# s transposed by a round trip through HBM and VectorE instead of by TensorE

## The chip, the cores and the metric

The kernel runs on one Trainium2 chip, on all 8 cores of it. Each core works on two of the sixteen images with its own copy of all weights; the cores exchange nothing. The metric is the time on the device in microseconds (us), that of the slowest core. Before the change, three runs gave 311.81, 333.25 and 333.05 us; their median is 333.05 us.

## The reference

For each image, x has 256 channels and 128x128 pixels, in float32:

```
residual = bn_lrelu(w0 . x + b0)            # 256 -> 64 channels, 1x1 convolution
out      = bn_lrelu(w1 . residual + b1)     # 64 -> 64
out      = bn_lrelu(w2 . out + b2)          # 64 -> 64
Vt       = (out + residual) as 64 x 16384, each row divided by (1e-6 + its L1 norm)
mat      = Vt Vt^T                          # 64 x 64
proj     = inv(mat) Vt ;  pf = proj x^T     # 64 x 256
result   = pf^T Vt                          # 256 x 16384
```

where bn_lrelu scales and shifts each channel and then takes v if positive, else 0.1 v. The kernel calls the sum `out + residual` s. It needs s twice: as the moving operand of the output product, with channels on partitions, and for the Gram product `[x ; s] s^T`, which sums over pixels and so needs both x and s with pixels on partitions. "Turning" in this text is that transposition.

## The kernel before

An image is cut into 8 steps of 2048 pixels, so a core has T = 16 steps of 2 MB of x. The work goes in 16 turns, one for each step, and then an end part.

In turn u, TensorE does `conv0(u)` (128 small matmuls), `gram_of(u-2)` in four quarters, `conv2(u-1)`, `conv1(u)`, and at the end of the turn `turn_s(u-1)`: eight 128x128 transposes of s into `out_ps`. VectorE copies the turned s out of PSUM (`evac_s(u-2)`, L520), turns x itself in four pieces of 32x32 blocks (`turn_x(u-1, 0..3)`, L509), and adds s (`add_s(u-1)`, L516). ScalarE does the three leaky activations (`leaky0(u)` L426, `leaky2(u-1)` L440, `leaky1(u)` L433) and the sum of absolute values (`l1_of`, L447). The tile `turned` has two buffers, by the parity of the step.

The Gram matrix of image 0 is whole after turn 9; its 27 inversion steps (`INVERSE`, Newton rounds of two small matmuls and two small VectorE operations each) are spread over `place(0..5)` of turns 10 to 14. In turn 15 the output of image 0 begins: `output(n)` is one product of 4 matmuls, ScalarE or VectorE copies it from PSUM to `out_s`, and every two of them make one store of 1 MB. After turn 15 come the last Gram products, the inversion for image 1 with outputs of image 0 between its steps, and then the outputs of image 1. There are 64 outputs and 32 stores, 33.5 MB.

The order on every engine is written out by hand. SyncE (the SP queue) issues all loads of x and all stores. `load_x(t)` (L202) may go out once `conv0(t-3)` is done and all four pieces of `turn_x(t-3)` are, because `xs` has three slots; it is four DMAs of 512 KB. Nothing else stands in that queue until the stores begin.

Of the kernel before, what the change touches and what calls it, by code (L numbers as in the profile page):

```python
# [6 lines left out]
BF16 = mybir.dt.bfloat16  # L7
# [4 lines left out]
P = 128  # L12
# [32 lines left out]
LOADS = 16 * SPACED  # L45
EARLY = 6
# [3 lines left out]
def projection_kernel(nc, x_steps, xt_steps, w0_t, w12_t, vec_cols, out_steps):  # L50
# [11 lines left out]
    INVERSE_TURN = STEPS + 2  # L62
# [3 lines left out]
    with ExitStack() as ctx:  # L66
# [18 lines left out]
        turned = sb("turned", [P, 2, CHUNKS, GW])  # L85
        r = sb("r", [P, 2, COLS])
        o1 = sb("o1", [P, COLS])
        o2 = sb("o2", [P, COLS])
        s_all = sb("s_all", [P, T, COLS])
        abs_out = sb("abs_out", [P, COLS], BF16)  # L90
# [43 lines left out]
        s_turned = sem("s_turned")  # L134
        s_evac = sem("s_evac")
# [28 lines left out]
        def inverse_at(turn, place):  # L164

            n = (turn - INVERSE_TURN) * PER_TURN + place
            return n if 0 <= n < len(INVERSE) else None
# [17 lines left out]
        def pair_of(n):  # L185
            return (0, 0, 1, 1, 1, 2)[n] if n < EARLY else n % PAIRS

# [4 lines left out]
        assert inverse_at(T - 1, 0) is None  # L192

        @block.sync
        def _(sp):
# [6 lines left out]
            def load_x(t):  # L202
                wait(sp, conv0_done, t - X_SLOTS + 1)
                wait(sp, xt_ready, PIECES * (t - X_SLOTS + 1))
                for k in range(SPACED):
                    spaced_in(t, k).then_inc(x_loaded[t % X_SLOTS], 16)
# [19 lines left out]
        def _(pool):  # L226
# [10 lines left out]
            for b in range(B):  # L237
                pool.wait_ge(rows_summed, b + 1)
                nc.gpsimd.tensor_tensor(e[:], row_sums[:], minus_half[0:K, 0:1], ALU.pow
                                        ).then_inc(rows_rooted, 1)  # L240

        @block.tensor
        def _(pe):
            def conv0(t):
# [3 lines left out]
                wait(pe, o2_ready, t - 1)  # L248
# [22 lines left out]
            def conv2(t):  # L271
                pe.wait_ge(o1_ready, t + 1)
                if t + 1 < T:
                    pe.wait_ge(r_ready, t + 2)
                for h, c in ((0, 0), (1, 1), (0, 1), (1, 0)):
                    own = slice(h * K, (h + 1) * K)
                    mm = nc.tensor.matmul(conv_ps[c * K:(c + 1) * K, 2 + h, :], w12[own, 1],  # L277
# [3 lines left out]
            def turn_s(t):  # L281
                pe.wait_ge(s_ready, t + 1)
                wait(pe, s_evac, t)
                if t == T - 2:
                    pe.wait_ge(out_evac["act"], 2)
                for q in range(PER_HALF):
                    mm = nc.tensor.transpose(out_ps[:, q // 4, (q % 4) * P:(q % 4 + 1) * P],  # L287
                                             s_all[:, t, q * P:(q + 1) * P], ident[:])
                mm.then_inc(s_turned, 1)

            def gram_of(t, qs):
                first, last = t % STEPS == 0, t % STEPS == STEPS - 1
                if qs[0] == 0:
                    pe.wait_ge(s_evac, t + 1)
# [3 lines left out]
                for q in qs:  # L298
                    if q == PER_HALF // 2:
                        pe.wait_ge(xt_ready, PIECES * (t + 1))  # L300
                    for c in range(HALVES):
                        mm = nc.tensor.matmul(gram_ps[c * K:(c + 1) * K, 0:GW],  # L302
                                              turned[:, t % 2, c * PER_HALF + q, C:GW],
                                              turned[:, t % 2, c * PER_HALF + q, :],
                                              start=(first and q == 0), stop=(last and q == PER_HALF - 1))
                if qs[-1] == PER_HALF - 1:
                    mm.then_inc(gram_done, 1)
# [28 lines left out]
            def output(n):  # L336
# [3 lines left out]
                if j % (HALVES * STEPS) == 0 and ct == 0:  # L340
                    pe.wait_ge(proj_ready, HALVES * (b + 1))
                if group_before(n) is None:

                    pe.wait_ge(*((s_evac, T - 2), (o1_ready, T), (o2_ready, T))[pair_of(n)])
                else:
                    pe.wait_ge(out_evac[taken_by(group_before(n))], taken_until(group_before(n)))
                if n == EARLY:
                    pe.wait_ge(s_evac, T)
                pair = bank_pair(n)
                by_quad = s_all[:, first:first + HALVES].rearrange("p h (m i a) -> p i h m a", i=QUADS, a=SIDE)  # L350
# [8 lines left out]
            for turn in range(T):  # L359
                last, old = step_at(turn, 1), step_at(turn, 2)  # L360
# [4 lines left out]

# [315 lines left out]
```

## Time and profile before

| what | us |
|---|---|
| runs | 311.81, 333.25, 333.05 (median 333.05) |
| the profiled execution | 311.81 |
| its span, slowest core (core 4) | 310.0 |
| TensorE matmuls busy | 261.0 (84%) |
| VectorE busy | 159.5 (51%) |
| ScalarE busy | 123.9 (40%) |
| DMA: mean rate over the span | 219 GB/s |

The profile is of one execution, and spans of the cores go from 302.4 to 310.0 us. The execution's own time is its span and 1.81 us around it. Busy time says how long an engine had an instruction in work; which engine sets the end is told by the chain of waits. The page also cuts the span in 40 slices of 7.75 us and gives for each the rate of the DMA engines.

### The profile page before, as it was taken

The page shows a single profiled execution, that of the slowest core. Times are in us where ns is not written, and L with a number is a line of the kernel's source. Part 1 is how long each engine was busy: PE and PEld are TensorE (multiplying, and loading weights), DVE is VectorE, ACT ScalarE, POOL GpSimd, SP SyncE. Part 2 cuts the span into 40 slices and gives each one's busy share as a digit, 9 for nine tenths or more (in the row PEclk, how much of TensorE's full clock was granted, in tenths as well). Part 3 has the DMA queues.
Part 4 walks back from the last instruction along what each step waited for, and adds up shares of the span by engine and source line. Part 5 has one row for each costly group of instructions (what it writes and reads, how often), then busy time and mean ns, then how long its engine had stood idle before and what let it go on. Part 6 is the DMA issues. An engine that isn't in the chain of part 4 may idle for free.

```text
span 310.0 us, 7483 instructions; the slowest of 8 cores (302.4 to 310.0 us)
## 1 busy us (share of the span) xinstructions
PE 261.0 (84%) x3372; PEld 136.0 (44%) x3372; DVE 159.5 (51%) x235; ACT 123.9 (40%) x130; POOL 2.7 (1%) x10
## 2 busy tenths in 40 slices
PE   0366997999999699999998999999999978776660
PEld 0233663654664445656755656444333323222220
DVE  0251754746755726788875778364433323434431
ACT  0134344344245053441451424752576563323331
POOL 0100000000000000000000000000000000000000
PEclk9999999999999999999999999999999999799995
DMA  5999176565574471624726340035499999999996
GB/s 139 315 308 309 61 217 166 164 196 174 177 257 135 156 272 48 230 87 186 231 87 232 122 151 4 15 124 237 169 368 354 341 355 358 351 352 348 349 356 261
DMA packets 22543, 67.92 MB, mean 219 GB/s; under 512 B 1776, under 2 KB 1904, under 8 KB 18416
## 3 DMA queue, kind: packets, MB, share of 16 engines
q1 hardware_dynamic: 22016, 67.12, 63.0%
q8 instruction: 26, 0.43, 0.6%
q10 hardware_dynamic: 496, 0.34, 0.5%
q14 instruction: 5, 0.04, 0.0%
HBM read 33.89 MB, written 33.55 MB: 218 GB/s over the span
## 4 chain that ended last, share of the span: by engine, by line
PE 67%; DMA 20%; DVE 5%; issue 3%; ACT 3%; ACTq 1%; SPq 0%; DVEq 0%
PE gram_ps L302 23%; PE conv_ps L256 19%; DMA out_steps<-out_s 17%; PE out_ps L287 5%; PE conv_ps L277 5%; PE conv_ps L353 4%; PE conv_ps L267 4%; DMA w0T<-w_t 3%; DVE out_s L529 2%; PE out_ps L353 2%; PE inv_ps L322 1%; DVE turned L509 1%; ACT out_s L454 1%; ACT r L426 1%; ACTq L414 1%
## 5 line engine op out<-in xcount | busy, mean ns | idle before, releaser
L302 PE MATMUL gram_ps<-turned 128*64 128x320 f32 x512 | 77.8, 438 | 1.7 <-DVE turned L509 1.7
L256 PE MATMUL conv_ps<-xs,w0T 32*64 32x256 f32 x2048 | 62.5, 386 | 18.2 <-DMA w0T<-w_t 12.8
L509 DVE STREAM_TRANSPOSE turned<-xs 128x1024 f32<-128x1024 f32 x64 | 75.1, 1215 | 4.4 <-DMA xs<-x_steps 4.4
L256 PEld LDWEIGHTS conv_ps<-xs,w0T 32*64 32x64 f32 x2048 | 47.5, 135 | 29.2 <-issue 20.0
L353 PE MATMUL conv_ps<-s_all,proj 64*128 64x512 f32 x168 | 46.4, 644 | 8.7 <-ACT out_s L454 7.2
L302 PEld LDWEIGHTS gram_ps<-turned 128*64 128x64 f32 x512 | 35.4, 137 | 36.6 <-issue 14.9
L426 ACT ACTIVATE r<-conv_ps,bn_bias,bn_scale 128x1024 f32<-128x1024 f32 x16 | 19.3, 1204 | 77.5 <-PE conv_ps L256 77.5
L454 ACT ACTIVATE out_s<-conv_ps 128x1024 f32<-128x1024 f32 x32 | 32.4, 1022 | 32.3 <-DMA out_steps<-out_s 23.8
L516 DVE TENSOR_TENSOR s_all<-r,o 128x1024 f32<-128x1024 f32 x16 | 19.5, 1219 | 38.5 <-ACT o L440 38.5
L440 ACT ACTIVATE o<-conv_ps,bn_bias,bn_scale 128x1024 f32<-128x1024 f32 x16 | 19.3, 1204 | 37.4 <-PE conv_ps L277 37.4
L520 DVE COPY turned<-out_ps 128x1024 f32<-128x1024 f32 x16 | 19.6, 1224 | 22.5 <-PE out_ps L287 22.5
L353 PE MATMUL out_ps<-s_all,proj 64*128 64x512 f32 x88 | 24.3, 628 | 7.1 <-ACT out_s L454 7.1
L353 PEld LDWEIGHTS conv_ps<-s_all,proj 64*128 64x128 f32 x168 | 14.0, 190 | 26.4 <-ACT out_s L454 15.8
L454 ACT ACTIVATE out_s<-out_ps 128x1024 f32<-128x1024 f32 x16 | 16.3, 1022 | 19.2 <-DMA out_steps<-out_s 14.1
L529 DVE COPY out_s<-conv_ps 128x1024 f32<-128x1024 f32 x10 | 12.2, 1224 | 17.4 <-DMA out_steps<-out_s 13.6
L433 ACT ACTIVATE o<-conv_ps,bn_bias,bn_scale 128x1024 f32<-128x1024 f32 x16 | 19.1, 1196 | 1.3 <-PE conv_ps L267 1.3
L287 PE MATMUL out_ps<-ident,s_all 128*128 128x128 f32 x128 | 17.5, 280 | 1.7 <-DVE s_all L516 1.7
L447 ACT ACTIVATE abs_out<-s_all 128x1024 bf16<-128x1024 f32 x16 | 16.9, 1058 | 4.4 <-DVE s_all L516 4.4
L277 PE MATMUL conv_ps<-o,w 64*64 64x512 f32 x128 | 17.4, 615 | 1.4 <-ACT r L426 1.4
L267 PE MATMUL conv_ps<-r,w 64*64 64x512 f32 x128 | 16.7, 591 | 1.5 <-ACT r L426 1.5
L287 PEld LDWEIGHTS out_ps<-ident,s_all 128*128 128x128 f32 x128 | 13.7, 141 | 8.5 <-DVE s_all L516 7.0
L322 PEld LDWEIGHTS inv_ps<-rounds 128*64 128x64 f32 x68 | 7.4, 135 | 18.6 <-DVE rounds L577 9.8
(62 smaller groups left out, 99.2 us busy)
## 6 DMA issues: line engine op xcount, KB each, us to landing
xs<-x_steps SPq DMA_DIRECT2D x64, 512.0 KB, 7.0
out_steps<-out_s SPq DMA_DIRECT2D x32, 1024.0 KB, 7.1
w0T<-w_t ACTq DMA_DIRECT2D x4, 64.0 KB, 8.2
w<-w_t ACTq DMA_DIRECT2D x2, 32.0 KB, 7.1
vecs<-vec_cols ACTq DMA_DIRECT2D x1, 7.5 KB, 7.1
```

The costliest lines, as they stand in the source:

```text
L256: mm = nc.tensor.matmul(conv_ps[c * K:(c + 1) * K, i, 0:HALF], w0T[own, k, ct], xs[own, t % X_SLOTS, ct, k, c * HALF:(c + 1) * HALF], star ...
L267: mm = nc.tensor.matmul(conv_ps[h * K:(h + 1) * K, c, :], w12[own, 0], r[own, t % 2, h * CH:(h + 1) * CH], start=True, stop=True)
L277: mm = nc.tensor.matmul(conv_ps[c * K:(c + 1) * K, 2 + h, :], w12[own, 1], o1[own, c * CH:(c + 1) * CH], start=True, stop=True)
L287: mm = nc.tensor.transpose(out_ps[:, q // 4, (q % 4) * P:(q % 4 + 1) * P], s_all[:, t, q * P:(q + 1) * P], ident[:])
L302: mm = nc.tensor.matmul(gram_ps[c * K:(c + 1) * K, 0:GW], turned[:, t % 2, c * PER_HALF + q, C:GW], turned[:, t % 2, c * PER_HALF + q, :], ...
L353: mm = nc.tensor.matmul(pair[:, c, :], proj[own, b, ct * P:(ct + 1) * P], by_quad[own, i], start=True, stop=True)
L426: nc.scalar.activation(r[:, t % 2].rearrange("p (m i a) -> p i m a", i=QUADS, a=SIDE), conv_ps[:, :, 0:HALF].rearrange("p i (m a) -> p i m ...
L440: nc.scalar.activation(o2[:], conv_ps[:, 2:4, :].rearrange("p c n -> p (c n)"), ACT.Prelu, bias=bn_bias[:, 2:3], scale=bn_scale[:, 2:3], a ...
L454: nc.scalar.activation(out_s[:, j % OUT_SLOTS, :, ct].rearrange("p h (c n) -> p c h n", c=HALVES), bank_pair(n)[:].rearrange("p c (h n) -> ...
L509: nc.vector.transpose(turned[:, t % 2, own, 0:C].rearrange("p m (j b) -> p m j b", b=SIDE), xs[:, t % X_SLOTS].rearrange("p ct k (m a) -> ...
L516: nc.vector.tensor_tensor(s_all[:, t], r[:, t % 2], o2[:], ALU.add).then_inc(s_ready, 1)
L520: nc.vector.tensor_copy(turned[:, t % 2, :, C:GW].rearrange("p (c m) k -> p m c k", c=HALVES), out_ps[:].rearrange("p s (m c k) -> p (s m) ...
```

## The change

Three things change together.

1. s is no longer turned by TensorE. `turn_s`, `evac_s` and the tile `o2` go. SyncE sends s(t) to a tensor in HBM (`send_s`, one DMA of 512 KB), and one turn later brings it back in another arrangement (`fetch_s`, four DMAs of 128 KB, each to 32 partitions, in runs of 1 KB) to `s_quads`, which has two buffers. VectorE turns it from there in 32x32 blocks (new `turn_s`). The issues are interleaved with the loads of x on SyncE: `send_s(t)`, `fetch_s(t-1)`, `load_x(t+3)`.
2. A load of x is two DMAs of 1 MB.
3. The order changes. `conv2(u-1)` opens the turn. The second half of the Gram product of step u-3 stands between `conv0(u)` and `conv1(u)`, the first half of that of step u-2 at the end of the turn. `add_s` comes after the first piece of `turn_x`. Ten outputs instead of six come ahead of the last inversion.

```diff
+            def fetch_s(t):
+                sp.wait_ge(s_sent[t % 2], 16 * (t // 2 + 1))
+                wait(sp, s_transposed, t - 1)
+                for i in range(QUADS):
+                    sp.dma_start(s_quads[i * SIDE:(i + 1) * SIDE, t % 2].rearrange("p c k n -> p (c k) n"),
+                                 s_moved[t, :, i].rearrange("(g k) n -> k g n", k=SIDE)
+                                 ).then_inc(s_placed[t % 2], 16)
+            def send_s(t):
+                sp.wait_ge(s_ready, t + 1)
+                sp.dma_start(s_moved[t].rearrange("p i n -> p (i n)"), s_all[:, t]).then_inc(s_sent[t % 2], 16)
...
-            for t in range(1, T):
+            for t in range(1, X_SLOTS):
                 load_x(t)
-            for j in range(STORES):
+            for t in range(T - 1):
+                send_s(t)
+                if t > 0:
+                    fetch_s(t - 1)
+                if t + X_SLOTS < T:
+                    load_x(t + X_SLOTS)
+            fetch_s(T - 2)
+            store(0)
+            send_s(T - 1)
+            store(1)
+            fetch_s(T - 1)
+            for j in range(2, STORES):
                 store(j)
...
 # TensorE, one turn
+                if last is not None:
+                    conv2(last)
+                place(0)
                 conv0(turn)
...
+                if older is not None:
+                    gram_of(older, range(4, 6))
...
+                    gram_of(older, range(6, 8))
...
                 conv1(turn)
...
                 if old is not None:
+                    gram_of(old, range(0, 4))
                 place(5)
-                if last is not None:
-                    turn_s(last)
...
 # VectorE
-            def evac_s(t):
-                dve.wait_ge(s_turned, t + 1)
-                nc.vector.tensor_copy(turned[...], out_ps[...]).then_inc(s_evac, 1)
+            def turn_s(t):
+                dve.wait_ge(s_placed[t % 2], MOVES * (t // 2 + 1))
+                wait(dve, gram_done, HALVES * (t - 1))
+                nc.vector.transpose(
+                    turned[:, t % 2, :, C:GW].rearrange("p (c m) (k b) -> p m c k b", c=HALVES, b=SIDE),
+                    s_quads[:, t % 2].rearrange("p c k (m a) -> p m c k a", a=SIDE)).then_inc(s_transposed, 1)
...
 # VectorE, one turn: turn_x(last, 0), add_s(last), turn_x(last, 1), turn_s(old), turn_x(last, 2), turn_x(last, 3)
```

`conv2` now writes `out_ps`, `leaky2` writes straight into `s_all`, and `add_s` adds there in place. `leaky0` writes r, and the output products read s, without the arrangement by blocks. `l1_of` puts its unused result into r as float32 instead of into a bfloat16 tile.

## Rows read from the trace of the kernel before

**Rows 1.** The cores: span and mean granted TensorE clock.

```profile
core 4: 310.0 us, clock 0.984
```

**Rows 2.** The chain of waits in turn 6: start us, duration us, what.

```profile
78.98 3.64 PE conv_ps L256 x128
82.62 2.30 PE gram_ps L302 x16
84.92 1.02 PE conv_ps L277 x8
85.94 0.86 PE conv_ps L267 x8
86.80 2.31 PE gram_ps L302 x16
89.10 1.02 PE out_ps L287 x8
```

**Rows 3.** The page's slices: GB/s of the DMA engines, 7.75 us each.

```profile
GB/s 139 315 308 309 61 217 166 164 196 174 177 257 135 156 272 48 230 87 186 231 87 232 122 151 4 15 124 237 169 368 354 341 355 358 351 352 348 349 356 261
```

**Rows 4.** Groups: busy us, mean ns of one | idle before, releaser.

```profile
L287 PE MATMUL out_ps<-ident,s_all 128*128 128x128 f32 x128 | 17.5, 280 | 1.7 <-DVE s_all L516 1.7
L509 DVE STREAM_TRANSPOSE turned<-xs 128x1024 f32<-128x1024 f32 x64 | 75.1, 1215 | 4.4 <-DMA xs<-x_steps 4.4
L582 DVE TENSOR_TENSOR rounds<-inv_ps,rounds 64x64 f32<-64x64 f32 x36 | 8.1, 226 | 2.4 <-PE inv_ps L324 1.3
L577 DVE SCALAR_TENSOR_TENSOR rounds<-inv_ps,shift 64x64 f32<-64x64 f32 x24 | 5.2, 216 | 12.8 <-PE inv_ps L322 12.6
```

**Rows 5.** The chain of waits in turns 0 and 1, nothing beside it yet.

```profile
21.11 1.21 ACT o L433
...
27.61 1.12 PE conv_ps L277 x8
28.76 1.21 ACT o L440
29.99 1.23 DVE s_all L516
```

**Rows 6.** Three loads of x: issues, and us to landing, min/median/max.

```profile
L200 SPq DMA_DIRECT2D xs<-x_steps x4: 368/470/470, 135.9 to 137.4; - x4
DMA to landing us min/median/max: 4.1/5.4/6.6
...
L200 SPq DMA_DIRECT2D xs<-x_steps x4: 368/470/1367, 84.8 to 86.3; - x4
DMA to landing us min/median/max: 5.3/6.6/7.8
...
L200 SPq DMA_DIRECT2D xs<-x_steps x4: 368/470/1390, 62.2 to 63.7; - x4
DMA to landing us min/median/max: 5.3/7.3/9.8
```

**Rows 7.** The first store, 1 MB, alone; then its stretch (clock, DMA share, GB/s last).

```profile
L211 SPq DMA_DIRECT2D out_steps<-out_s x1: 360/360/360, 200.5 to 200.5; - x1
DMA to landing us min/median/max: 3.9/3.9/3.9
...
201.00:204.00 3.00, 3.00 (x24) 1.37 (x20) 1.54 (x2) 0.98 (x3) 0.00 (x0) 1.00 0.86 352
```

**Rows 8.** Timeline of TensorE near an idle piece; then that stretch (PE busy first, clock third from last).

```profile
265.02 1.27 PE L353 MATMUL out_ps<-s_all,proj 64*128 64x512 f32 x4 [2.42 <-ACT out_s L454]
...
262.00:268.00 6.00, 3.56 (x12) 0.84 (x8) 2.15 (x2) 1.95 (x2) 0.00 (x0) 0.82 1.02 360
```

**Rows 9.** The chain of waits: start of turn 15, last Gram product, last copy.

```profile
189.16 3.64 PE conv_ps L256 x128
...
213.11 4.46 PE gram_ps L302 x32
...
302.75 1.22 DVE out_s L529
```

More of the change, by code:

```diff
@@ L44 @@
 SPACED = 4
-LOADS = 16 * SPACED
-EARLY = 6
+EARLY = 10
+AMID = 19
 PAIRS = 3
@@ L236, in _, with root_rows @@
                                     ).then_inc(root_ready, 1)
-            for b in range(B):
+            def root_rows(b):
                 pool.wait_ge(rows_summed, b + 1)
@@ L240, in _ @@
                                         ).then_inc(rows_rooted, 1)
+            for b in range(B):
+                root_rows(b)
         @block.tensor
@@ L272, in conv2 @@
                 pe.wait_ge(o1_ready, t + 1)
-                if t + 1 < T:
-                    pe.wait_ge(r_ready, t + 2)
+                wait(pe, o2_ready, t)
+                if t == T - 1:
+                    pe.wait_ge(out_evac["act"], 3)
                 for h, c in ((0, 0), (1, 1), (0, 1), (1, 0)):
                     own = slice(h * K, (h + 1) * K)
-                    mm = nc.tensor.matmul(conv_ps[c * K:(c + 1) * K, 2 + h, :], w12[own, 1],
+                    mm = nc.tensor.matmul(out_ps[c * K:(c + 1) * K, h, :], w12[own, 1],
                                           o1[own, c * CH:(c + 1) * CH], start=True, stop=True)
                 mm.then_inc(conv2_done, 1)
[L281 to L289, printed above, removed]
             def gram_of(t, qs):
@@ L359, in _ @@
             for turn in range(T):
-                last, old = step_at(turn, 1), step_at(turn, 2)
+                last, old, older = step_at(turn, 1), step_at(turn, 2), step_at(turn, 3)
                 def place(p):
@@ L459, in _ @@
                 last = step_at(turn, 1)
+                if last is not None:
+                    leaky2(last)
                 leaky0(turn)
@@ L463, in _ @@
                 if last is not None:
-                    leaky2(last)
+                    l1_of(last)
+                if turn == T - 1:
+                    evac_output(1)
                 leaky1(turn)
                 if turn == T - 1:
-                    evac_output(1)
-                if last is not None:
-                    l1_of(last)
+                    evac_output(2)
             leaky2(T - 1)
-            evac_output(2)
+            evac_output(3)
             l1_of(T - 1)
-            for n in range(3, GROUPS):
+            evac_output(4)
+            for n in range(5, GROUPS):
                 if taken_by(n) == "act":
@@ L600, in _ @@
             for turn in range(T):
-                last, old = step_at(turn, 1), step_at(turn, 2)
+                last, old, older = step_at(turn, 1), step_at(turn, 2), step_at(turn, 3)
                 def place(p):
```

142 lines of the change are left out of this document (70 added, 72 removed).

## The prediction

> **What bounds the kernel now.** The view of the cores comes first [rows 1]: core 4 is the slowest, 310.0 us, at a granted clock of 0.984, so TensorE ran at its full level nearly throughout. Then the chain of waits [rows 2]: in a turn in mid-kernel it is TensorE alone, without a gap: 3.64 + 2.30 + 1.02 + 0.86 + 2.31 + 1.02 = 11.15 us. The page's slices show the other bound [rows 3]: up to slice 29 the DMA engines have slack after the first loads (2 MB in 11.15 us is 188 GB/s), and from slice 30 to 39 they move 341 to 368 GB/s, which is the stores. So there are two stretches: turns bounded by TensorE up to about 189 us, where turn 15 starts [rows 9], and an end of 310.0 - 189.1 = 120.9 us, bounded by 33.5 MB of stores.
>
> **What is removed.** Eight transposes per turn, 1.02 us of the chain [rows 2, 4]. TensorE's own turn would be 10.13 us. VectorE's copy of the turned s is replaced by a transpose of as many elements (1.15 us from start to start, as the turn_x pieces; busy 1.215 [rows 4]); its four pieces of turn_x, the sum and that copy are 4.6 + 1.23 + 1.2 = 7.1 us of a turn of 11.15 [rows 4, 5].
>
> **What is added is a loop.** The new order ties each turn together in a ring. I follow s from TensorE to SyncE and back:
> - conv2(u-1) opens turn u: 1.12 us; leaky2 1.21; add_s 1.23, one after the other as in turn 1 of before [rows 5]. So s(u-1) is ready 3.6 us into the turn.
> - Only then does SyncE pass its wait in send_s(u-1). fetch_s(u-2) is queued behind that wait, though its own data were sent a turn ago.
> - VectorE's turn_s(u-2) waits for the fetch, and turn_x pieces 2 and 3 of step u-1 stand behind it in VectorE's order.
> - TensorE's gram half of step u-2 (2.31 us) waits for turn_s, and the next turn's conv2 stands behind it.
> - SyncE's load_x(u+2) waits for piece 3 of turn_x(u-1), so it is issued 2.3 us after turn_s ends (two pieces of 1.15), that is, just where the next turn starts.
>
> Before, this load went out in mid-turn, since turn_x waited for nothing but x. Now it goes out at the start of a turn, 3.6 us ahead of the send, on the same queue. Does the small transfer pass the big one? The four DMAs of one load answer it [rows 6]. Issued at 84.8 and up to 86.3 us, they land from 90.1 to 94.1 us, so the spacing is 4.0 / 3 = 1.3 us for 512 KB: one behind the other, not all together at the end. A queued DMA waits for those ahead of it. So send and fetch land only after the whole load.
>
> The Trainium skill states this as a rule ("DMA: Bandwidth & Descriptors", section on queues, rings and completion order): each DMA engine takes a queue's descriptors in ring order. By that rule the turn is the loop of 16.0 us worked out below, without it the 12.4 us of rival 1; the trace's even landings agree with the rule.
>
> **The turn, from load issue to load issue:**
> - load of 2 MB, first issue to last landing: twelve of the trace's mid-kernel loads lie between 137.4 + 6.6 - 135.9 = 8.1 and 63.7 + 9.8 - 62.2 = 11.3, with 9.3 for the one at 84.8 [rows 6]. I take 9.5. That it is two DMAs instead of four saves about 1 us of SyncE's issuing, beside the data, and I count nothing.
> - send, 512 KB behind it: a lone store of 1 MB moved at 352 x 3 us in a stretch 86% busy, 2.6 us [rows 7], so 1.3.
> - fetch, 512 KB: no row shows it. The spacing of the loads' landings gives 1.3 to 2.0 [rows 6]; it has shorter runs and 32 partitions a piece, so at half the rate it would be 3.1. I take 1.55, in the nearest row's range.
> - turn_s 1.25 and two pieces of turn_x 2.3 [rows 4]; semaphore steps 0.1.
>
> Sum: 9.5 + 1.3 + 1.55 + 1.25 + 2.3 + 0.1 = 16.0 us per turn instead of 11.15. TensorE then idles 16.0 - 10.13 = 5.9 us a turn. TensorE's clock may fall on that: after 2.42 us of idling it was granted 0.82 over a stretch of 6 us [rows 8]. But the send is ready 3.6 us after the turn's start and its place in the queue comes at 9.5, so a half-rate Gram half and conv2 (2.3 + 1.1 us more) still hide behind the load.
>
> **The start.** Turn 1 opens at 22.3 with conv2(0), which waits for o1 [rows 5]. add_s(0) ends at 22.3 + 3.6 = 25.9; three pieces of turn_x behind it end at 29.4, and load_x(3) lands at 38.9. In turn 2 conv0(1) ends at 27.1, leaky0 and conv1 at 29.3, leaky1 at 30.6, conv2(1) to add_s at 34.2. The send waits for the load: 38.9 + 1.3 + 1.55 = 41.8; turn_s and the two pieces end at 45.3, where turn 3 starts and load_x(4) is issued. The loads of steps 4 to 15 stand in front of the sends of turns 3 to 14: twelve turns, 192 us, to 237.3.
>
> **The inversion of image 0.** Its VectorE steps at places 2 to 4 now stand between turn_s and the load's release: 3 x (0.226 + 0.216) = 1.3 us in each of turns 11 to 13 [rows 4], and, with saving the Gram matrix, an estimated 2 us in turn 10. Its matmuls fall into TensorE's idle time. That is 6 us, so turn 15 starts at 243.3 instead of 189.1, 54 us later.
>
> **The end.** No load is in front any more. The first store goes out 10.6 us into turn 15 (before: 200.5 - 189.1 = 11.4 [rows 7, 9]). The last Gram half is done about 33 us after the turn's start instead of 213.1 + 4.5 - 189.1 = 28.5 [rows 9], since conv2(15), send, fetch and turn_s(15) follow one another. But ten outputs instead of six stand ahead, so stores are still there to move. 33.5 MB at 353 GB/s is 95 us of the 120.9; the 2 MB of s still to move in that part take 6 us of the 26 in which the engines had been short of stores. I leave the end at 121 us, with 3 us to either side.
>
> **Costed at nothing:** plainer access in leaky0 and the output products, the float32 result of l1_of, conv2 into out_ps, the two fewer issues. Each lies under the DMA loop in the turns and under the stores in the end; if that cover went, they would be worth tenths of a us a turn.
>
> **Sum against the profiled execution** (span 310.0, its time 311.81, so 1.8 us around it): 243.3 + 121 + 1.8 = 366 us, 17% over 311.81. That execution is 21 us under the median of the three runs, 333.05; 366 is 10% over that one.
>
> **Rivals.**
> 1. *The small transfers do not wait for the load* (chance 0.10). Then the ring over TensorE sets the turn: 3.6 to s ready, the send's issue 0.36 and up to four fetch issues of 0.47 each [rows 6, 7] and a landing, together 5 us, then turn_s 1.25, Gram half 2.31, semaphores 0.2: 12.4 us. The even landings speak against it, and that the issuing DMAs have another direction than loads is all that speaks for it. Turn 3 starts at 43, then 12 x 12.4, 2 for the inversion, 121 and 1.8: 317 us.
> 2. *The round trip is hidden, and TensorE stays the bound* (0.08), the case of the other side. It needs the fetch to land within 10.13 - 3.6 - 1.25 - 2.31 - 0.1 = 2.9 us of s being ready, with the load out of the way. A turn is then 10.13: 311.8 less 12 x 1.02 [rows 2]: 300 us. Against it: a single store of 1 MB alone took 3.9 us to land [rows 7].
> 3. *The return goes at half rate* (0.12): 3.1 instead of 1.55 us, 17.55 us a turn, 12 x 1.55 more: 385 us. Its runs are 1 KB and its pieces go to 32 partitions.
>
> For rival 3 there is a rule: the Trainium skill ("SBUF — State Buffer", section on the DMA port swizzle) says that 32 or 64 adjacent partitions reach only 8 of the 16 ports. By its figures an estimate for 512 KB is 2.4 us; no row of this trace shows it.
>
> **How the numbers follow.** The forecast has 0.70. Its own range is a load between 8.1 and 10.5 us as a mean, which is 14.6 to 17.0 a turn, or 349 to 378 us. The range of 8 in 10 takes in nearly all of rival 3 and goes down to 325, where it leaves out rival 2 and most of rival 1: 325 to 388. A measurement of this kernel can tell about 2% from no change. Slower by over 2%: forecast 0.70, rival 3 0.12, and half of rival 1, 0.87; within 2%: the rest of rival 1, 0.05; faster: 0.08.
>
> **What the changed profile would show.** In the chain of waits of a mid turn, the DMA into s_quads or xs, turn_s and then the Gram half, with TensorE idle some 6 us before the Gram matmuls of step u-2. Turns 16 us apart, and 12 to 13 us for turn 15 when no load is in front. The send's landing 7 us after its issue in turns 3 to 14, and under 4 in turn 15: this is the step on which the forecast rests. If the send lands in 3 to 4 us throughout, rival 1 is right; if turns are 10.1 us and the chain is TensorE alone, rival 2; if the four fetch DMAs land over 3 us apart in all, rival 3. A start of turn 15 far from 243 us, or an end part far from 121, would show the rest wrong.

## The result, and the profile after

The changed kernel takes **403.54 us** (median of 12 executions, 401.46 to 409.77). The comparable executions give a ratio of **1.291** to the kernel before, with a 95% interval of 1.285 to 1.297: slower by 29%. The kernel before has executions near 312 and near 333 us, and the ratio is taken over the former, while 333.74 is the median of all its twelve. The profiled execution took 402.31 us, the one of before 311.81. The forecast was 366 us, with a range of 325 to 388: the direction was right, and the loss came out 90.5 us where 54 were forecast.

The slowest core, the page's slices (7.75 us each in rows 3, 10.0 us here), the chain's shares and the groups that matter:

```profile
core 4: 400.5 us, clock 0.865
...
PEclk9999586779697786969888878797999999699997
GB/s 199 298 220 173 143 150 168 214 108 304 98 226 189 127 287 49 294 55 265 125 193 90 226 80 238 71 245 2 211 223 249 262 348 405 165 357 353 350 370 327
...
DMA 35%; PE 35%; DVE 12%; SPq 8%; ACT 6%; issue 2%; ACTq 0%; DVEq 0%
...
L331 PE MATMUL gram_ps<-turned 128*64 128x320 f32 x512 | 98.7, 534 | 45.3 <-DVE turned L554 45.3
L554 DVE STREAM_TRANSPOSE turned<-s_quads 128x1024 f32<-128x1024 f32 x16 | 19.9, 1245 | 104.3 <-DMA s_quads<-s_moved 104.3
...
s_moved<-s_all SPq DMA_DIRECT2D x16, 512.0 KB, 6.7
s_quads<-s_moved SPq DMA_DIRECT2D x64, 128.0 KB, 5.2
```

What to see: the mean clock fell from 0.984 [rows 1] to 0.865. TensorE idles 45.3 us ahead of its Gram products, all of it released by VectorE's transpose of s (L554), and that transpose itself idles 104.3 us, all of it released by the fetch. The chain that was TensorE alone in a turn [rows 2] now goes through four engines and a DMA. One turn of it (start, us, what):

```profile
118.45 1.26 DVE turned L554
119.75 4.53 PE gram_ps L331 x16
124.29 1.62 PE out_ps L314 x8
125.93 1.21 ACT s_all L469
127.17 1.24 DVE s_all L548
...
129.28 1.05 SPq L220
130.97 4.50 DMA s_quads<-s_moved
135.50 1.26 DVE turned L554
```

From one L554 to the next is 17.05 us. The DMAs of that turn, in the order in which SyncE issues them: the load, the send, the four fetches (issue ns min/median/max, first and last issue; then us from issue to landing):

```profile
L212 SPq DMA_DIRECT2D xs<-x_steps x2: 546/589/632, 122.0 to 122.6; - x2
DMA to landing us min/median/max: 7.6/8.6/9.6
...
L227 SPq DMA_DIRECT2D s_moved<-s_all x1: 343/343/343, 128.4 to 128.4; - x1
DMA to landing us min/median/max: 5.6/5.6/5.6
...
L220 SPq DMA_DIRECT2D s_quads<-s_moved x4: 377/804/1316, 128.9 to 131.0; - x4
DMA to landing us min/median/max: 4.1/4.5/4.8
```

The load lands at 122.6 + 9.6 = 132.2, the send at 134.0 and the last fetch at 131.0 + 4.5 = 135.5. Turn_s and two pieces of turn_x later, at 139.1, the next load is issued. That is the ring of the forecast, and it can be measured term by term. Over the twelve loads of steps 4 to 15, from first issue to last landing: **11.1 us** as a mean (9.6 to 13.6) where 9.5 was taken; the send lands 1.4 us behind the load (forecast 1.3); the last fetch 1.5 behind the send (1.55); the rest, turn_s and two pieces of turn_x, takes 3.6 (3.65) up to turn 9, and 5.5 to 6.4 in turns 10 to 14, where the forecast had 3.65 + 1.3.

### The profile page after: what moved, and what is told of

Its sections match the earlier page's. It is cut to its first block, busy times and chain, and to the rows that moved or that the text cites. A ratio compares the mean times of both kernels' runs of the same rounds, so it can differ in the third digit from the quotient of the medians.

```text
span 400.5 us, 7259 instructions; the slowest of 8 cores (387.7 to 400.5 us)
## 1 busy us (share of the span) xinstructions
PE 277.8 (69%) x3244; PEld 130.9 (33%) x3244; DVE 161.3 (40%) x235; ACT 124.2 (31%) x130; POOL 2.7 (1%) x10
## 4 chain that ended last, share of the span: by engine, by line
DMA 35%; PE 35%; DVE 12%; SPq 8%; ACT 6%; issue 2%; ACTq 0%; DVEq 0%
DMA s_quads<-s_moved 21%; PE gram_ps L331 15%; DMA out_steps<-out_s 11%; SPq L220 7%; PE out_ps L314 5%; DVE turned L554 4%; DVE s_all L548 4%; ACT s_all L469 4%; PE conv_ps L291 3%; PE conv_ps L383 3%; PE conv_ps L302 3%; PE out_ps L383 3%; DMA w0T<-w_t 3%; DVE out_s L562 2%; PE inv_ps L350 1%
## 5 line engine op out<-in xcount | busy, mean ns | idle before, releaser
L331 PE MATMUL gram_ps<-turned 128*64 128x320 f32 x512 | 98.7, 534 | 45.3 <-DVE turned L554 45.3
L331 PEld LDWEIGHTS gram_ps<-turned 128*64 128x64 f32 x512 | 43.3, 167 | 93.8 <-DVE turned L554 54.7
L554 DVE STREAM_TRANSPOSE turned<-s_quads 128x1024 f32<-128x1024 f32 x16 | 19.9, 1245 | 104.3 <-DMA s_quads<-s_moved 104.3
L469 ACT ACTIVATE s_all<-out_ps,bn_bias,bn_scale 128x1024 f32<-128x1024 f32 x16 | 19.3, 1205 | 109.2 <-PE out_ps L314 109.2
L463 ACT ACTIVATE o<-conv_ps,bn_bias,bn_scale 128x1024 f32<-128x1024 f32 x16 | 19.3, 1205 | 48.8 <-PE conv_ps L302 48.8
L548 DVE TENSOR_TENSOR s_all<-r,s_all 128x1024 f32<-128x1024 f32 x16 | 19.6, 1226 | 24.9 <-ACT s_all L469 24.9
L350 PE MATMUL inv_ps<-rounds 128*64 128x64 f32 x68 | 11.7, 258 | 21.4 <-DVE rounds L610 14.3
L482 ACT ACTIVATE out_s<-out_ps 128x1024 f32<-128x1024 f32 x17 | 17.4, 1022 | 23.8 <-PE out_ps L383 13.0
L302 PE MATMUL conv_ps<-r,w 64*64 64x512 f32 x128 | 21.0, 732 | 4.2 <-ACT r L457 4.2
L562 DVE COPY out_s<-conv_ps 128x1024 f32<-128x1024 f32 x11 | 13.5, 1224 | 22.5 <-DMA out_steps<-out_s 14.5
L350 PEld LDWEIGHTS inv_ps<-rounds 128*64 128x64 f32 x68 | 7.6, 147 | 44.6 <-DVE rounds L610 25.4
L314 PE MATMUL out_ps<-o,w 64*64 64x512 f32 x128 | 20.0, 699 | 2.6 <-ACT o L463 2.6
L475 ACT ACTIVATE r<-s_all 128x1024 f32<-128x1024 f32 x16 | 16.7, 1047 | 0.4 <-DVE s_all L548 0.4
L352 PE MATMUL inv_ps<-rounds 128*64 128x64 f32 x72 | 12.4, 257 | 0.4 <-DVE rounds L615 0.4
```

The source lines that it names most:

```text
L302: mm = nc.tensor.matmul(conv_ps[h * K:(h + 1) * K, c, :], w12[own, 0], r[own, t % 2, h * CH:(h + 1) * CH], start=True, stop=True)
L314: mm = nc.tensor.matmul(out_ps[c * K:(c + 1) * K, h, :], w12[own, 1], o1[own, c * CH:(c + 1) * CH], start=True, stop=True)
L331: mm = nc.tensor.matmul(gram_ps[c * K:(c + 1) * K, 0:GW], turned[:, t % 2, m, C:GW], turned[:, t % 2, m, :], start=(first and q == 0), sto ...
L350: nc.tensor.matmul(inv_ps[0:K, 0:K], r_now, r_now, start=True, stop=True).then_inc(inv_product, 1)
L469: nc.scalar.activation(s_all[:, t], out_ps[:].rearrange("p c n -> p (c n)"), ACT.Prelu, bias=bn_bias[:, 2:3], scale=bn_scale[:, 2:3], alph ...
L482: nc.scalar.activation(out_s[:, j % OUT_SLOTS, :, ct].rearrange("p h (c n) -> p c h n", c=HALVES), bank_pair(n)[:].rearrange("p c (h n) -> ...
```

## The experiments

**The theories.** The first (Q in the expectations) is the forecast's: the send and the return wait behind the 2 MB load, and the ring runs through the load. Its rivals are that TensorE's clock is what lengthens the turn (it is granted 0.75 to 0.81 in turns 3 to 9, and the Gram half takes 4.53 us instead of 2.31), that the return is slow by its shape, and, for turns 10 to 14, that something of the inversion stands in the ring. "A turn" below is the mean from conv2 to conv2 over turns 3 to 9, on the slowest core; the changed kernel has 17.76. The cores of one execution differ: in the changed kernel the turn is 17.0 to 17.9 us and the load, as a mean of steps 4 to 15, 9.2 to 11.1. Where a claim hangs on less than that, the mean of the eight cores stands beside it; for the changed kernel it is a turn of 17.4, a load of 10.4 and a clock of 0.81. Most experiments are a single execution, against 401.5 to 409.8 us in twelve of the changed kernel: 393 us is told apart from it, 402 is not.

**Another queue for s.** Send and fetch go to ScalarE's own queue, and SyncE's holds only the loads:

```diff
@@ ScalarE, in turn t, behind leaky2(last)
+    send_s(last)
+    fetch_s(last - 1)
@@ SyncE
-    send_s(t); fetch_s(t - 1)
     load_x(t + X_SLOTS)
```

> The changed kernel, but s is sent and fetched by DMAs that ScalarE issues on its own queue, at the same place of the turn (after leaky2); the loads of x stay alone on SyncE. Theory Q (in one queue, send and fetch wait for the load of x ahead of them): the round trip no longer waits for the load, so the time from the send's issue to the last fetch landing falls from 7 us to about 5, turns 3 to 9 fall from 17.4 us to 12.5 to 15.5 (the upper end if TensorE stays at half clock in the Gram half), total 350 to 378 us instead of 403. Rival L (the ring over TensorE, its half-rate clock and the bare latency of the round trip set the turn, the load is no part of it): turns stay within 0.5 us of 17.4, total 400 to 407.

Measured: 403.08 us, 17.3 a turn. Its DMAs:

```profile
L212 SPq DMA_DIRECT2D xs<-x_steps x2: 540/586/632, 119.8 to 120.4; - x2
DMA to landing us min/median/max: 6.4/8.0/9.6
...
L465 ACTq DMA_DIRECT2D s_moved<-s_all x1: 345/345/345, 125.2 to 125.2; - x1
DMA to landing us min/median/max: 6.2/6.2/6.2
...
L458 ACTq DMA_DIRECT2D s_quads<-s_moved x4: 389/642/847, 125.6 to 127.7; - x4
DMA to landing us min/median/max: 4.9/5.0/5.1
```

Without the load in its queue, the send takes 6.2 us, and the last fetch lands 13.0 us after the load's issue (119.8 to 132.8) where it was 13.5 in the turn above. As a mean of steps 4 to 15 and of the eight cores it is 13.7 us in both. So the place in the queue does not set the time, and theory Q's 12.5 to 15.5 us a turn failed. The order does differ: behind the load in one queue, none of the 96 sends of steps 4 to 15 landed before it (0.75 us behind it at least); on the other queue 12 of 96 did. That the load's bytes, in flight on the same DMA engines, are what holds the return is argued here; the half load below tests it. The Trainium skill says it of engines that issue ("DMA: Bandwidth & Descriptors", section "Issuing engines are not separate DMA queues"): their DMAs run on the same 16 DMA engines and interleave. The trace agrees, with 13.7 us on either queue.

**Half the load.** From step 3 on only half the bytes of x are loaded:

```diff
     for ct in range(CT):
-        sp.dma_start(xs[:, t % X_SLOTS, ct], rows[:, :, ct, t % HALVES]
+        own = slice(0, SPACED if t < X_SLOTS else SPACED // 2)
+        sp.dma_start(xs[:, t % X_SLOTS, ct, own], rows[:, own, ct, t % HALVES]
```

> The changed kernel, but from step 3 on each load of x brings only half of its bytes (two DMAs of 512 KB), so the rest of x is stale. Theory Q: the load lands some 4 to 5 us earlier, so that the round trip starts as soon as s is ready; turns 3 to 9 fall from 17.4 to 12.5 to 15.5 us, total 345 to 378. Rival L: the load is not in the ring, turns stay within 0.7 us of 17.4, total 395 to 404.

Measured: 375.79 us (a second execution took 382.46), 15.9 a turn; 15.2 as a mean of the cores.

```profile
L213 SPq DMA_DIRECT2D xs<-x_steps x2: 390/468/547, 94.5 to 94.9; - x2
DMA to landing us min/median/max: 3.7/4.8/5.9
...
L221 SPq DMA_DIRECT2D s_quads<-s_moved x4: 474/581/1361, 100.2 to 102.0; - x4
DMA to landing us min/median/max: 3.4/3.5/5.3
```

The load now lands in 6.3 us (94.5 to 100.8), about where the send is issued (99.8), so nothing large is in front. Still the last fetch lands at 107.3, 7.5 us after the send's issue (5.5 to 8.0 over turns 3 to 9, 6.4 as a mean of the cores, where the changed kernel has 7.8). That is what it costs from send to fetch with little beside it, and of the 4.8 us by which the load is shorter only 1.9 show in the turn (2.2 as a mean of the cores). A second ring, over TensorE, takes over: send, fetch, turn_s, Gram half, conv2, leaky2, sum. It is the one that the chain of the changed kernel above walks: 7.1 us from the send's issue to the last fetch's landing (128.4 to 135.5), 1.3 for turn_s, and 8.7 from its end to the next send's issue (119.7 to 128.4), together 17.1. Of these 8.7 the half-rate Gram half and conv2 are 2.8 (4.53 + 1.62 against the 2.31 and 1.06 at full level). Core 0 of the same execution shows that this ring holds the turn too: its loads took 9.05 us in turns 3 to 9, 2.1 less than those of core 4, and its turn was still 17.25.

**The clock.** Fillers, that is, products whose result is never read, keep TensorE busy in its idle time, in turns 2 to 9; the first with 30 of them, then with 14, then 14 of them on top of the half load:

```diff
+    if turn < INVERSE_TURN:
+        for _ in range(FILLER):
+            nc.tensor.matmul(inv_ps[:, CH - P:CH], ident[:], ident[:], start=True, stop=True)
     gram_of(old, range(0, 4))
```

> The changed kernel with 30 more matmuls of 128x128 on the identity matrix, to an unused bank, ahead of the first Gram half in turns 2 to 9, which fill 4 us of TensorE's idle time and hold its clock. Theory Q: granted clock of turns 3 to 9 near 1.0 instead of 0.80, Gram half 2.3 instead of 4.5 us, but the send still waits for the load: turns 3 to 9 within 0.7 us of 17.4, total 398 to 405. Rival L: each of those turns is 2 to 2.8 us shorter, total 380 to 389.

> The changed kernel with 14 instead of 30 extra matmuls on the identity matrix ahead of the first Gram half in turns 2 to 9 (the 30 took 7.0 us and stood in the way themselves; 14 take 3.3). They end before the fetched s lands and hold TensorE's clock. Theory Q (fetch landing is set by the load of x ahead: 13.5 us from the load's issue to the last landing): turns 3 to 9 stay at 17 us, total 398 to 405. Theory R (the ring over TensorE sets the turn: half-rate Gram half and conv2, and 7 us of round trip that the load hardly moves): turns 3 to 9 fall by the 2.8 us of half clock to 14.3 to 15.0, total 380 to 388.

> Half loads of x from step 3 on (the rest of x is stale) and the 14 extra matmuls in turns 2 to 9. Beside the run with the 14 matmuls alone it gives what the load is worth at full clock. Theory Q: turns 3 to 9 at 14.3 to 14.8 us, some 2.5 less than with the full load. Theory R: also 14.3 to 14.8, and the same as with the full load within 0.4 us.

Measured: 425.12, 407.25 and 369.75 us. One run of fillers of the first kernel, on core 0, and then turns 3 to 9 (from:to, length, busy PE, PE load, DVE, ACT, POOL, clock, share of DMA, GB/s) of the changed kernel, of the first on its core 7, of the second and of the third:

```profile
106.64 6.96 PE L421 MATMUL inv_ps<-ident 128*128 128x128 f32 x60
...
52.72:177.04 124.32, 89.53 (x1234) 42.89 (x1232) 49.85 (x42) 32.55 (x35) 0.00 (x0) 0.79 0.60 179
...
50.51:178.22 127.71, 120.65 (x1654) 85.17 (x1652) 49.85 (x42) 32.55 (x35) 0.00 (x0) 1.00 0.59 174
...
50.12:183.32 133.20, 106.05 (x1431) 63.35 (x1429) 49.85 (x42) 32.55 (x35) 0.00 (x0) 0.89 0.59 167
...
48.38:148.15 99.77, 95.69 (x1431) 60.16 (x1429) 49.85 (x42) 32.55 (x35) 0.00 (x0) 1.00 0.49 149
```

The first was mis-sized: its fillers take 6.96 us instead of the idle 4. Its total says nothing of the theories. Its cores 2 to 5, the slowest of which gives the 425, were granted 0.81 to 0.82 though TensorE was never idle, and took 20.5 to 20.6 us a turn; cores 0 and 6 had a clock of 1.00 and a turn of 17.2, which is TensorE's own work with the fillers. But cores 1 and 7 had a clock of 1.00 and turns of 17.55 and 18.25, longer than that work (120.6 / 7 = 17.2), with loads of 11.3 and 12.0 us. So a full clock with a full load does not shorten the turn: the same two cores of the changed kernel have 17.5 and 17.4.

The second agrees, though it did not hold the clock throughout: 0.89 over turns 3 to 9, and a turn of 19.0 us; as a mean of the cores 17.7 at 0.90 instead of 17.4 at 0.81. The third, with half the load, holds 1.00 and takes the turn from 15.9 to 14.25 us (15.2 to 14.1 as means). TensorE is busy there for 95.7 of 99.8 us, fillers included, so the fillers may hide a part of the gain. So there are two rings of nearly one length, 13.6 + 3.6 = 17.2 us over the load (from its issue to the fetch's landing, and the rest) and 17.1 over TensorE at the low clock. With the clock nearly relieved the turn stays at 17.7, with half the load it comes to 15.2, and with both to 14.1, all as means of the cores. At the raised clock the half load is worth 3.6 us (17.7 to 14.1); the clock shows once the load is out of the way.

**The shape and order of the return.** One fetch of 512 KB to 128 partitions in place of four to 32 each (s then arrives in another arrangement); and the fetch issued ahead of the send:

```diff
-    for i in range(QUADS):
-        sp.dma_start(s_quads[i * SIDE:(i + 1) * SIDE, t % 2]..., s_moved[t, :, i]...)
+    sp.dma_start(s_quads[:, t % 2]..., s_moved[t]...)
@@ the other kernel
-    send_s(t)
-    if t > 0: fetch_s(t - 1)
+    if t > 0: fetch_s(t - 1)
+    send_s(t)
```

> The changed kernel, but the fetch is one DMA of 512 KB, contiguous, to all 128 partitions, so s comes back in the wrong arrangement, with the same bytes. Theory S (the four pieces of 32 partitions in 1 KB runs move at half rate and cost SyncE four issues): the time from the send's issue to the landing falls from 7.0 to 4.5 to 5.5 us, turns 3 to 9 fall by 1.5 to 2.5 us, total 370 to 385. Rival (only bytes and latency count): within 0.5 us a turn, total 397 to 405.

> The changed kernel, but SyncE issues fetch_s(t-1) ahead of send_s(t), so the fetch no longer stands behind the wait for the new s; it goes out right behind the load of x, at the start of the turn. Theory Q (queue): it lands 10.2 + 1.5 to 3 us after the load's issue, turns of 15 to 17 us, total 375 to 400. Theory R: the ring over TensorE loses leaky2, add_s and the send; then the load ahead in the queue is what is left and gives the same 15 to 17 us. If transfers passed each other freely, turns would fall to 11 to 12 us, total 320 to 335.

Measured: 392.4 us, 17.1 a turn, and 394.77 us, 17.4 a turn. The plain return gains 0.65 us a turn (0.7 as a mean of the cores), where 1.5 to 2.5 were expected. Its fetch lands 1.2 us behind the send instead of 1.5, where rival 3 had 1.55 us to find. In the second, load and fetches:

```profile
L212 SPq DMA_DIRECT2D xs<-x_steps x2: 551/584/617, 122.1 to 122.7; - x2
DMA to landing us min/median/max: 6.2/7.9/9.7
...
L220 SPq DMA_DIRECT2D s_quads<-s_moved x4: 562/670/943, 123.4 to 125.9; - x4
DMA to landing us min/median/max: 8.5/8.6/8.8
```

The four fetches, issued 1.3 us behind the load and waiting for nothing, take 8.5 to 8.8 us each, where the same fetches took 4.1 to 4.8 above, and land at 134.4, 2.0 us behind the load's last landing at 132.4. Of all runs this one shows most plainly that 512 KB issued behind 2 MB comes after it. The turn gains 0.4 us, and 0.8 as a mean of the cores.

**Turns 10 to 14.** The chain of the changed kernel in turn 12:

```profile
228.63 1.25 DVE turned L554
...
230.18 0.48 PE inv_ps L350 x2
230.91 1.92 PE conv_ps L302 x8
233.23 2.89 PE gram_ps L331 x16
```

Conv1 stands between turn_s and the Gram half. In the other turns conv1 is long done by then (131.72 in a turn whose Gram half begins at 136.80). What ties it to the fetch: TensorE's product of the inversion at place 3 is issued ahead of conv1 and waits for VectorE's step at place 2, which VectorE's order has behind turn_s. The experiment moves places 2 and 3 and the save of the Gram matrix ahead of turn_s:

```diff
     place(1)
-    turn_s(old)
     place(2)
     ...  # save_gram(0), in the one turn that has it
     place(3)
+    turn_s(old)
     turn_x(last, 2)
```

> The changed kernel, but in VectorE's order the inversion steps at places 2 and 3 (and the saving of the Gram matrix) stand ahead of turn_s instead of behind it. Theory P (TensorE's product at place 3, ahead of conv1, waits for VectorE's step at place 2, which waits behind turn_s for the fetch): turns 10 to 14 fall from 20.4 to about 17.5 to 18.5 us, total 8 to 14 us less than 403; turns 3 to 9 unchanged. Rival (turns 10 to 14 are longer by the sum of their own inversion instructions, which are the same in either order): total within 3 us of 403.

Measured: 395.96 us. Turns 11 to 13 take 17.4, 17.3 and 17.1 us instead of 20.7, 20.4 and 20.4. The chain there:

```profile
209.84 1.26 DVE turned L554
211.13 4.06 PE gram_ps L331 x16
...
221.82 5.26 DMA s_quads<-s_moved
227.11 1.26 DVE turned L554
```

Conv1 is gone from it, and the rest of the ring in those turns is 4.1 instead of 6.3 us. Not all of 3 x 3.2 us reached the end: 7 to 8 us did, a little less than the 8 to 14 expected. The turns on either side did not gain on this core: turn 10 takes 20.0 us where it took 18.1, and turn 14 20.6 where it took 20.1.

**The size of the load's DMAs.** A landing of 11.1 us was to be explained where the kernel before has 8.1 to 11.3 [rows 6]. The kernel before with its loads as two DMAs of 1 MB, as the change has them; the same kernel with four DMAs of 512 KB cut in the pattern of the 1 MB ones; and the changed kernel with four of 512 KB, alone and with 14 fillers:

```diff
@@ before, two of 1 MB
+    for ct in range(CT):
+        sp.dma_start(xs[:, t % X_SLOTS, ct], rows[:, :, ct, t % HALVES])
@@ before, four of 512 KB in that pattern
+    for ct in range(CT):
+        for k in (0, 2):
+            sp.dma_start(xs[:, t % X_SLOTS, ct, k:k + 2], rows[:, k:k + 2, ct, t % HALVES])
@@ changed kernel, four of 512 KB
+    for k in range(SPACED):
+        sp.dma_start(xs[:, t % X_SLOTS, :, k], rows[:, k, :, t % HALVES])
```

> The kernel before with one part of the change alone: each load of x from step 1 on is two DMAs of 1 MB instead of four of 512 KB. If the larger DMAs are what made a load land 11.1 us after its first issue in the changed kernel instead of 9.5, it shows here too (10.5 to 11.5), with no effect on the time, as TensorE bounds the turn: 0.98 to 1.02 of before. If they are not, loads land in 8.5 to 10 us, and the time is the same too.

> The kernel before with loads of four DMAs of 512 KB, but cut as the 1 MB loads are: one channel half each (ct) and two neighbouring k instead of one k and both ct. If the size of the DMA is what delays the landing, a load takes 9 to 10 us as before and the time is 0.99 to 1.01 of before. If the pattern is, it takes 11 to 12 us and the time is 1.01 to 1.03.

> The changed kernel with loads of x of four DMAs of 512 KB, as before. If the 1 MB DMAs slow the load, turns 3 to 9 fall by 1 to 1.6 us and the total to 380 to 392; if the cause is elsewhere (traffic of the neighbouring core, or reads and writes mixed), 398 to 407, and loads still land 10.5 to 11.5 us after the first issue.

> The changed kernel with four loads of 512 KB and the 14 extra matmuls in turns 2 to 9. Theory D (two rings of nearly the same length: the DMA ring of load, send, fetch, turn_s and two pieces of turn_x, and the ring over TensorE with half clock; relieving one leaves the other): with both relieved, the load takes 9.5 to 9.7 us, and turns 3 to 9 are 9.6 + 1.4 + 1.5 + 3.65 = 16.1 us, within 0.7, against 17.8 in the changed kernel, 17.0 with four loads alone and 19.0 with the matmuls alone; total 385 to 395. If something else sets the turn, it stays at 17 to 18.

Measured on the kernel before: 321.44 us against 313.47 with the 1 MB loads, a ratio of **1.027** (1.020 to 1.034), where no effect was expected. With the halved ones the four executions took 333.55 to 334.76 us and the kernel before 311.58 to 335.0 on the same chip, so these times settle nothing. The landings tell more. As a mean of steps 4 to 15 and of the eight cores, a load lands 9.1 us after its issue in the kernel before, 10.0 with the 1 MB DMAs and 9.0 with the halved ones. So it is the size of the DMA, not its pattern, and it is worth about 1 us. Single cores scatter by more than that (9.1 to 11.9 with the 1 MB DMAs, 8.4 to 10.6 with the halved ones), and a comparison of one core with one other would show anything from -1.5 to 3.5 us. A load of the 1 MB kind, and conv0 of turn 1 in the timeline:

```profile
L208 SPq DMA_DIRECT2D xs<-x_steps x2: 539/578/617, 79.8 to 80.4; - x2
DMA to landing us min/median/max: 8.7/9.7/10.7
...
25.77 6.60 PE L259 MATMUL conv_ps<-xs,w0T 32*64 32x256 f32 x128 [4.03 <-DMA xs<-x_steps]
```

The later landing hurts even before there is a ring: conv0 of turn 1 waits 4.03 us for x and conv2(0) starts at 33.85 instead of 27.61 [rows 5]; over the cores it starts at 28.4 to 34.4 with the 1 MB DMAs, 27.0 to 31.3 with the halved ones and 25.4 to 28.5 in the kernel before. The Trainium skill has a rule for the other way ("DMA: Bandwidth & Descriptors", section "Rules for kernel authors"): the most bandwidth with at least 1 MiB per DMA. For a load that others wait for, the measurement decides: about 1 us later to land, and 8 us more in the total.

In the changed kernel the four loads land in 9.4 us as a mean of the cores instead of 10.4, and the turn is 16.7 instead of 17.4. The total, 402.15 us, is no shorter, where 380 to 392 was expected. The clock in this run was 0.77 to 0.84, 0.74 to 0.77 in turns 3 to 9, and the ring over TensorE took the load's place: cores 0, 3 and 4 had loads of 8.5 us and still turns of 16.4 to 16.6, with send and fetch landing later behind the load. With the fillers it is 393.05 us, with loads of 9.5 and a turn of 17.1 as means. Here the account by two rings missed: it expected 16.1 within 0.7 once both rings were relieved (the clock was 0.93). The load did not shrink further, and the send took 6.5 us to land where it took 5.8 without the fillers. Against the filler kernel with 1 MB loads (a turn of 17.7 and loads of 10.8) the four loads gave 0.6 us a turn.

One more run joins the four loads, the fillers and the moved places:

> As the run before, and with the inversion steps at places 2 and 3 ahead of turn_s on VectorE. Theory D and P: turns 3 to 9 of 16.1 us within 0.7, turns 11 to 13 of 16.5 to 17.5 instead of 20.4; total 372 to 385.

Measured: 385.63 us (a second execution took 388.74), 16.9 a turn, turns 11 to 13 17.3, 18.6 and 14.9. Total and turn lie just outside what was expected (372 to 385, and 16.8 at most). The gains add up to 18 us of the 90.

**The return a turn ahead.** ScalarE issues the send, and the fetch of the same step after the leaky1 that follows, so that it is asked for a turn ahead of its turn_s; SyncE has the loads and stores alone, and places 2 and 3 are ahead of turn_s. Then the same with four loads:

```diff
@@ ScalarE
     leaky2(last)
+    send_s(last)
     leaky1(turn)
+    fetch_s(last)
```

> s is sent and fetched by DMAs that ScalarE issues on its own queue, the send after leaky2 and the fetch of the same step after leaky1 of the same turn, a turn ahead of its use; in VectorE's order the inversion steps at places 2 and 3 stand ahead of turn_s. Nothing in a turn then waits for a transfer that was issued in it. Theory Q (the changed kernel is slow because the return is waited for in the turn in which load, send and fetch are issued): turns of 10.2 to 11.5 us, bounded by TensorE or by 3 MB a turn, total 295 to 325 us, against the profiled 312 and the median of 334 before. Rival (the round trip takes more DMA time than the turn has): turns of 12 us and more, total over 330.

> The kernel in which ScalarE issues the send and, a turn ahead of its use, the fetch, now with four loads of 512 KB. Loads land about 1.5 us earlier; where turns waited for x or for the fetch behind it, they fall from 14.2 us to 12.5 to 13.5, total 335 to 348 us. Still slower than the kernel before (313).

Measured: 352.88 and 356.95 us (two more executions took 357.29 and 362.68), 14.2 a turn, where turns of 10.2 to 11.5 and a total of 295 to 325 were expected; and 341.82 us in a single execution, 13.6 a turn. Three and four turns of them (columns as before), and pieces of the first's chain:

```profile
63.00:107.00 44.00, 39.92 (x536) 18.50 (x536) 21.61 (x19) 13.95 (x15) 0.00 (x0) 0.76 0.72 218
...
60.00:117.00 57.00, 45.82 (x708) 22.93 (x712) 28.49 (x24) 18.60 (x20) 0.00 (x0) 0.92 0.77 231
...
55.49 7.83 DMA s_moved<-s_all
65.98 9.76 DMA s_quads<-s_moved
...
98.14 7.29 DMA s_moved<-s_all
```

Together the changes of the first give back 47 to 51 of the 90 us, with not a byte less to move. Some 8 of them are what moving the places gave by itself, so the return a turn ahead is worth about 40. The four loads may add 11 to 15 more; that compares executions on two chips. TensorE is busy 91% of the first stretch at a clock of 0.76, but it is not the only bound: in the same run core 4 has it busy for 31.3 of 44 us at a clock of 0.88, and its turns are as long (14.2). The return is still in the ring. From the send's issue to the last landing of its own fetch it takes 15.7 us as a mean (9.9 to 22.7 over steps 3 to 12 of the eight cores), more than a turn, and send and fetch are 52% of the slowest core's chain in turns 3 to 9; in the kernel with four loads 51%. None of these versions comes down to the kernel before, which took 310.69 to 315.3 us in six of seven executions on the chip of the first, and 311.58 at the least on that of the second.

## Why the prediction was right and where it was wrong

**Right: the waits.** VectorE's turn_s waits for the fetch, TensorE's Gram half for turn_s, SyncE's load for turn_x behind it. The send takes 5.6 us from issue to landing with the load in front, 6.7 over the kernel (7 was forecast). The terms of send 1.4, fetch 1.5 and rest 3.6 each came out within 0.15 us as means. The end part is 400.5 - 276.65 = 123.9 us against 121 with 3 to either side. With no load in front the two last sends land in 4.2 and 2.7 us, where under 4 was forecast for turn 15. Turn 15 itself is a miss: 14.1 us, where 12 to 13 was forecast.

**Wrong: the sizes, and that one ring sets the turn.** Turn 15 starts at 276.65, not 243.3. The 33.4 us stand in five steps, counted along the loads:

- *The load, 9.5 us, and "I count nothing" for two DMAs instead of four*: 11.1 measured, 12 x 1.6 = 19.2 us. This is the largest entry. It rests on rows 6, which are loads of four DMAs; the change's own loads are of another size. That size accounts for about 1 of the 1.6 us, by the landings on the kernel before (9.0 to 10.0) and on the changed one (9.4 to 10.4, four of 512 KB against two of 1 MB). The other 0.6 is not traced to anything, and is no more than the cores differ by. I had named the saving of an issue and given the larger DMA no price on the other side; the bounds of the term, 8.1 to 10.5 as a mean, were drawn from rows that did not show the operation.
- *The start, load_x(3)*: 15.3 us from issue to landing, and load_x(4) was issued at 50.5 instead of 45.3: 5.2 us. The forecast had 9.5 there too. The kernel before had shown a warning, which no row of the forecast took up: there the same load took 15.5 us on core 4, though with earlier loads in flight beside it until 28.8 (the lines below). In the changed kernel the earlier loads had landed by 28.64 and it was issued at 29.3. Over the eight cores it took 9.8 to 15.3 us. No run here shows why; the core moved 220 and 173 GB/s in the slices from 20 to 40 us, so it was not out of bandwidth.
- *The inversion, 6 us*: 12.4, so 6.4 more. The step counted only what VectorE puts between turn_s and the load. It missed that conv1 stands behind a product which waits for VectorE's place 2, and so for the fetch. "Its matmuls fall into TensorE's idle time" failed: they are what carries the wait to conv1. The run with the places moved shows it.
- *Send and fetch*: 1.2 us over twelve turns.
- *The slow clock "still hides behind the load"*: the account along the loads shows only 1.4 us of it, ahead of the last conv2. But the step failed: it asked whether 3.4 us more at half rate fit beside one load, and not how long the ring over TensorE is, which rival 1 had priced at 12.4 us at the full clock: a round trip of 5 us (7.1 measured), 2.31 for the Gram half (4.53), and conv2 at full level. That ring came to 17.1. So the forecast of 16.0 a turn would have been missed with its own load of 9.5 too, as two cores show: core 0 of the changed kernel with a load of 9.05 and a turn of 17.25, and core 0 of the run with four loads with 8.5 and 16.4.

The load of step 3 in the kernel before:

```profile
L200 SPq DMA_DIRECT2D xs<-x_steps x4: 368/703/1177, 20.1 to 22.3; - x4
DMA to landing us min/median/max: 8.1/10.2/13.4
```

The account follows one of two rings of equal length, so it says where the time stands and not that each entry would come back alone. 5.2 + 19.2 + 1.2 + 6.4 + 1.4 = 33.4; with 2.9 of the end part, 36.3. The forecast of the span, 364.3, and 36.3 is 400.6, against 400.5 in the profile. The 2.9 us of the end were not studied.

**"A queued DMA waits for those ahead of it"** held as a number and failed as a reason. On another queue the last fetch landed as long behind the load's issue, 13.7 us as a mean. The forecast's ring does not need the queue's order; it needs only that the return lands no sooner while the load's 2 MB are in flight. The Trainium skill's rule on ring order, cited in the prediction, agrees with the 96 sends that never landed ahead of their load, but the change of queue shows that it was not what set the time.

**The rivals.** Rival 1, small transfers that don't wait for the load, falls as told: each send behind the loads of steps 3 to 15 landed after its load, by 0.8 us at least on core 4. But the ring over TensorE that it names is there, nearly as long as the other. Rival 2, hidden, falls: 45.3 us of idle TensorE. Rival 3, half rate of the return, isn't borne out: the fetch lands 1.5 us behind the send, not 3.1, and one plain fetch to 128 partitions gained only 0.65 us a turn. In turn 15, with no load beside them, eight fetches landed from 285.2 to 290.6, 0.78 us apart; but they were issued 0.72 us apart as a mean, so this shows SyncE's issuing and not their rate. The estimate drawn from the Trainium skill, 2.4 us, is over what landed behind the load, and no run here shows the rate of these fetches by itself.

**Open.** Why a 1 MB DMA lands about 1 us later than two of 512 KB. Why the cores of one execution differ in the landing of the same load by 2 us: other cores' traffic on the same memory may be it, but that was not tried. Why relieving both rings gave 17.1 and not 16.1 us a turn. And why the round trip takes 15.7 us when it is asked for a turn ahead.

## What to carry to other kernels

A round trip through HBM is priced by what it waits for and who waits for it, not by its bytes: here 1 MB more per turn, with the DMA engines busy 0.60 of the time, cost 6 us and more a turn (17.76 against 11.15), because the return was asked for in the turn that needed it. Asking for it one turn earlier gave back some 40 of the 90 us with the same bytes. A second ring of the same length hides what the first one costs: each was seen only where the other had been relieved. And cores of one execution differ by as much as the effects looked for, so a term is compared over all of them. When an edit changes the shape of an operation, even one that looks like a saving, its duration is not in the rows of the old shape: a bound from neighbours has to be widened for it.

## What was not expected of the hardware

- A load of 2 MB as two DMAs of 1 MB landed 10.0 us after its first issue, as four of 512 KB 9.0 us, in otherwise one kernel and as means of eight cores, though the second needs two issues more.
- The same load, in one execution of the changed kernel, took 9.2 us on one core and 11.1 us on another, as means of twelve steps.
- 512 KB out to HBM, with the fetch of another 512 KB issued behind it, take 5.5 to 8.0 us from first issue to last landing with half a load in front, and a fetch of 128 KB issued 1.3 us behind 2 MB takes 8.5 to 8.8 us.
- TensorE at a clock of 1.00 gained nothing with the full load (17.55 and 18.25 us a turn on two cores, where they had 17.5 and 17.4 at 0.82 and 0.83), and 1.1 to 1.65 us with half of it.
